# Cross values: one product of 512 columns for the high probabilities, the halves added by VectorE

## What was changed

U's high and low parts are laid side by side in one tensor. Per block of 128 rows the two products of the high probabilities become one of 512 columns, which fills the PSUM bank; the product of the low probabilities with the high U is added to its first half. VectorE then forms x1b in two instructions instead of one.

```diff
-        Uhi, Ulo = s.sb("Uhi", [P, KT, C], F32R), s.sb("Ulo", [P, KT, C], F32R)
+        U = s.sb("U", [P, KT, 2, C], F32R)
...
-            return banks_p[n % 3][:, 0:2 * C], flat(Uhi[:, 2 * n:2 * n + 2]), flat(Ulo[:, 2 * n:2 * n + 2])
+            return banks_p[n % 3][:, 0:2 * C].rearrange("p (q c) -> p q c", c=C), U[:, 2 * n:2 * n + 2, 0], U[:, 2 * n:2 * n + 2, 1]
...
-                        dve.scalar_tensor_tensor(x1b[:, u % 4], bank_o[:, 0:C], tg[:, 0:1],
+                        dve.scalar_tensor_tensor(x1b[:, u % 4], bank_o[:, C:2 * C], tg[:, 0:1],
                                                  flat(XR[:, bass.ds(i, 1)] if not last else XR[:, i:i + 1]),
+                                                 ALU.mult, ALU.add).then_inc(x1_low, 1)
+                        dve.wait_ge(x1_low, i + 1)
+                        dve.scalar_tensor_tensor(x1b[:, u % 4], bank_o[:, 0:C], tg[:, 0:1], x1b[:, u % 4],
                                                  ALU.mult, ALU.add).then_inc(x1_made, 1)
...
-                            for n, (pt, uu) in enumerate(((pThi, Uhi), (pThi, Ulo), (pTlo, Uhi))):
-                                ins = pe.matmul(bank_o[:, 0:C], pt[:, P * q:P * (q + 1)], uu[:, q],
-                                                start=(q == 0 and n == 0), stop=(q == KT - 1 and n == 2))
+                            pe.matmul(bank_o, pThi[:, P * q:P * (q + 1)], flat(U[:, q]), start=(q == 0), stop=False, skip_group_check=True)
+                            ins = pe.matmul(bank_o[:, 0:C], pTlo[:, P * q:P * (q + 1)], U[:, q, 0], start=False, stop=(q == KT - 1),
+                                            skip_group_check=True)
                         ins.then_inc(pv_done, 1)
```

More of the change, by code:

```diff
@@ L220, in cross_attention @@
         pv_done, bias_added, x1_made = s.sem("pv_done"), s.sem("bias_added"), s.sem("x1_made")
+        x1_low = s.sem("x1_low")
         stats_made, mv_made, routed = s.sem("stats_made"), s.sem("mv_made"), s.sem("routed")
@@ L664, in batch_row @@
                                 at = P - 1 + P * q - PW * p
-                                ins = pe.matmul(bank[:, C * j:C * (j + 1)], VBD[:, p, at:at + P], Wo[:, p],
+                                ins = pe.matmul(bank[:, j], VBD[:, p, at:at + P], Wo[:, p],
                                                 start=(p == over[0]), stop=(p == over[-1]))
```

## What the kernel has to compute

```python
# B, N, C = 4, 1024, 256; 16 heads of 64; 77 rows of context
def xattn(x, context, Wq, Wk, Wv, Wo, bo):
    q, k, v = heads(x @ Wq), heads(context @ Wk), heads(context @ Wv)
    attn = softmax(einsum('bhnd,bhmd->bhnm', q, k) * 64 ** -0.5)
    out = einsum('bhnm,bhmd->bhnd', attn, v)
    return join(out) @ Wo + bo

x = x + tanh(g_xattn[0]) * xattn(layernorm(x), ctx_768, Wq, Wk, Wv, Wo, bo)
x = x + tanh(g_ffn[0]) * ffn(layernorm(x))      # windowed attention, and routed tokens with attention of their own
```

## The kernel as it stood

| what | value |
|---|---|
| median of 3 runs | 897.97 us (895.39 to 902.75) |
| profiled execution, its own time | 899.91 us |
| its span in the profile | 898.1 us |
| mean granted TensorE clock | 0.976 |
| TensorE busy | 828.4 us (92%) |
| VectorE busy | 516.2 us (57%) |
| ScalarE busy | 517.9 us (58%) |
| GpSimd busy | 254.6 us (28%) |
| chain that ended last, by engine | PE 77%, DVE 13%, ACT 5%, issue 3% |
| of it, L685 | 13% of the span |

### Its profile

How to read it: one execution, slowest core, us unless ns; L and a number is a source line. 1 busy time by engine, 2 the same in 40 slices (tenths; PEclk the granted TensorE clock), 3 DMA queues, 4 the chain that set the end, 5 groups by cost and what they waited for, 6 DMA issues and landing times.

```text
span 898.1 us, 20074 instructions
## 1 busy us (share of the span) xinstructions
PE 828.4 (92%) x7374; PEld 721.1 (80%) x7374; DVE 516.2 (57%) x1501; ACT 517.9 (58%) x2088; POOL 254.6 (28%) x217
## 2 busy tenths in 40 slices
PE   7999988998999699898899988999899898998995
PEld 6789978997999699777788777887788777886774
DVE  1567876676776566843445344454676654544553
ACT  2677757866885688365664457545565345633331
POOL 1143313322231344103340123401243015654000
PEclk8999999999999899998999999999999999999997
DMA  9611100010010010200011000100011003220000
GB/s 263 222 42 36 36 14 20 28 36 12 24 35 35 1 37 24 72 1 1 26 33 40 1 1 31 38 30 1 2 38 48 13 2 124 72 66 24 7 7 12
DMA packets 31686, 34.92 MB, mean 39 GB/s; under 512 B 4144, under 2 KB 29808, under 8 KB 31600
## 3 DMA queue, kind: packets, MB, share of 16 engines
q1 hardware_dynamic: 29920, 30.80, 10.5%
q0 software_dynamic: 960, 2.62, 0.9%
q10 hardware_dynamic: 720, 0.39, 0.2%
HBM read 16.50 MB, written 13.11 MB: 33 GB/s over the span
## 4 chain that ended last, share of the span: by engine, by line
PE 77%; DVE 13%; ACT 5%; issue 3%; DMA 1%; DVEq 0%; POOL 0%; SPq 0%
PE psum L1263 14%; PE psum L685 13%; PE psum L649 8%; PE psum L1371 6%; PE psum L1294 4%; PE psum L1393 4%; PE psum L1401 3%; PE psum L630 3%; PE psum L1350 3%; ACT cross_probs L402 2%; PE psum L581 2%; PE psum L1301 2%; PE psum L665 2%; PE psum L1646 2%; PE psum L597 2%
## 5 line engine op out<-in xcount | busy, mean ns | idle before, releaser
L402 ACT ACTIVATE cross_probs<-psum,cross_mx 128x77 f32<-128x77 f32 x512 | 159.3, 363 | 59.9 <-DVE cross_mx L490 59.7
L849 POOL TENSOR_TENSOR window_E<-window_E,window_wrc 128x768 f32<-128x768 f32 x64 | 92.6, 1466 | 254.1 <-DVE window_wrc L1179 247.3
L322 POOL TENSOR_TENSOR cross_probs<-cross_probs,cross_rc 128x1232 f32<-128x1232 f32 x32 | 72.4, 2261 | 224.6 <-DVE cross_rc L556 224.6
L402 ACT ACTIVATION_READ_ACCUMULATOR cross_probs<-psum,cross_mx 128x1 f32 x512 | 124.5, 245 | 0.0
L896 ACT ACTIVATE window_E<-psum,window_wmx 128x192 f32<-128x192 f32 x256 | 103.8, 441 | 30.0 <-DVE window_wmx L1129 30.0
L685 PE MATMUL psum<-cross_Uhi,cross_pThi 128*128 128x256 f32 x320 | 93.2, 291 | 5.4 <-DVE cross_pTlo L498 5.4
L685 PE MATMUL psum<-cross_Uhi,cross_pTlo 128*128 128x256 f32 x320 | 90.5, 283 | 0.0
L685 PE MATMUL psum<-cross_Ulo,cross_pThi 128*128 128x256 f32 x320 | 90.5, 283 | 0.0
L685 PEld LDWEIGHTS psum<-cross_Uhi,cross_pThi 128*128 128x128 f32 x320 | 61.1, 191 | 7.2 <-issue 4.9
L920 ACT ACTIVATE window_wpT<-psum 128x512 f32<-128x512 f32 x64 | 34.8, 594 | 55.2 <-PE psum L1350 55.1
L1129 DVE TENSOR_REDUCE window_wmx<-psum 128x4 f32<-128x768 f32 x64 | 58.2, 951 | 13.5 <-PE psum L1301 12.9
(11 more groups left out here) (248 smaller groups left out, 1959.1 us busy)
## 6 DMA issues: line engine op xcount, KB each, us to landing
all_XR<-x SPq DMA_DIRECT2D x4, 1024.0 KB, 13.2
x_rows<-cross_x1b SPq DMA_DIRECT2D x32, 128.0 KB, 1.7
all_XR<-cross_x1b SPq DMA_DIRECT2D x32, 128.0 KB, 2.0
z_rows<-all_XR SPq DMA_DIRECT2D x32, 128.0 KB, 1.7
out<-window_outb SPq DMA_DIRECT2D x32, 128.0 KB, 1.7
window_Wst<-WqkvT SPq DMA_DIRECT2D x1, 1536.0 KB, 6.3
cross_WqT<-xWqT SPq DMA_DIRECT2D x1, 1024.0 KB, 13.8
cross_Wo<-xWo SPq DMA_DIRECT2D x1, 1024.0 KB, 14.7
```

The source lines that it names most:

```text
L322: pool.tensor_tensor(pr, pr, cols(rc[:, t % 2], M), ALU.mult).then_inc(probs_made, 1)
L402: ins = act.activation(probs[:, t % 4, at], banks_s[j][:, M * hd - c0:M * (hd + 1) - c0], ACT.Exp, bias=mx[:, t % 2, hd:hd + 1], accum_out ...
L849: pool.tensor_tensor(e, e, cols(rc[:, t % 2, 4 * g:4 * g + 4], 3 * W), ALU.mult).then_inc(probs_made, 1)
```

## On the chip

Change in run time: +0.62%.

| what | before | after |
|---|---|---|
| median, 20 runs each | 900.05 us (893.77 to 904.92) | 904.96 us (900.56 to 910.04) |
| profiled execution, its span | 898.1 us | 904.9 us |

The ratio is 1.0062, with a 95% interval of 1.004 to 1.0084: slower by 0.6%, clear of noise. The 20 runs of the kernel before have a median 2.1 us higher than the three that stood ahead of the prediction.

A forecast was written before the change was run, and what follows sets the result against it. The prediction took TensorE to bound the kernel where the change acts, with 8.25 us a step. It set 2 to 4 us gained against about 3.5 us lost, a sum close to zero: 898.5 us, range 893 to 904 us.

The forecast's parts named there:

- the extra 0.5 us of VectorE is hidden there: Middle steps: the added VectorE instruction, 0.5 us with handover, fits in 1.1 us before TensorE wants the first low part.
- The gain: Product with U: ten matmuls fewer a tile save 0.06 to at most 0.13 us; 2 to 4 us over 32 tiles.
- the upper bound: Product with U: a fixed part of about 13 ns per matmul, one of three removed, gives at most 0.13 us a tile.
- The lower bound: Product with U: a block goes from 360 ns to 234 + 120 = 354 ns, saving 0.06 us a tile.
- The end of the cross attention: Last three tiles: x1b stands in the chain once per tile, so the added instruction is not hidden; about 1.5 us lost.
- the term for the borders between batch rows: Borders, where VectorE also splits U and G: 0.5 us each, plus about 0.5 us in the first row; 2 us lost.
- The strongest rival named: VectorE's chain has less slack in most steps; 0.5 us shows in all 32 tiles, 16 us, 912 us; slower by over 1%: 0.08.

## Afterwards

### Why the prediction was wrong

The change made the kernel 0.6% slower (900.05 to 904.96 us, ratio 1.0062, 1.004 to 1.0084); the forecast was no change, 898.5 us, at most 904. The main cause is the second VectorE instruction for each tile's new rows, at the borders between batch rows, where VectorE's chain had next to no slack. Over the cross attention (tiles 0 to 31) the kernel took 309.55 us before and 313.34 us after; with the new product but one VectorE instruction it took 306.49 us, and with the old product and the instruction issued twice 317.15 us. A step below is the time from one tile's x1b to the next.

- That TensorE bounds the middle steps, and that the extra 0.5 us of VectorE is hidden there, was right. A middle step went from 8.25 to 8.12 us. With the old product and the doubled instruction it stayed at 8.25 us.
- The gain was forecast as 2 to 4 us, 0.06 to 0.13 us a tile. It is 309.55 - 306.49 = 3.06 us, in the middle of that range: 0.12 us in a middle step, near the upper bound, and 0.06 us or less where TensorE makes G (6.77 for 6.83 us). The lower bound used 234 ns for a product of 512 columns, from another stage (24 in 5.61 us); here one of 512 and one of 256 columns take 3.47 us / 10 = 347 ns together, where three of 256 took 359. At 2.4 GHz their 768 columns are 320 ns, so what is left is 27 ns for two products and 39 for three, 13 ns each. The Trainium skill, page "TensorE: Matmul & The Clock Gate", section "Back-to-back issue gap", gives columns / 2.4 + 2.5 ns for an isolated product at the full clock; by that figure a product saved would be worth, as an estimate, 2.5 ns, 0.8 us over 320 of them. The runs show 3.59 - 3.47 = 0.12 us for ten, 12 ns each, and the measurement decides.
- The end of the cross attention was forecast to lose about 1.5 us. Against the kernel with one instruction the last two steps take 14.04 instead of 13.12 us, and the last tile's second instruction adds 0.52: 1.4 us. Right.
- **The step that failed** is the term for the borders between batch rows, where the added VectorE instruction was to cost "another 0.5 us each, and about 0.5 us more in the first row", 2 us in all. Measured against the kernel with one instruction, the three borders lose 62.16 - 59.82 = 2.34, 60.47 - 58.44 = 2.03 and 46.76 - 45.20 = 1.56 us, 5.9 us in all. (With two instructions at the borders alone the same three lose 1.96, 1.86 and 1.67 us.) The prediction took the slack of the one middle step that it had read, where TensorE works 4.66 us between one product and the next, and counted one delay per border. In the last two steps of a row TensorE makes G (query weights times keys, for the next row) instead of scores and works 1.09 + 1.94 = 3.03 us between products. VectorE needs 3.19 us from the start of x1b to the end of the first low part after the change, and 0.14 us pass to the next product: 3.33 us. Without the second instruction that is 2.81 us, which fits. In the next step the same path takes 197.55 - 194.11 = 3.44 us, 2.92 without the instruction. So these two steps turned from TensorE's to VectorE's, and a border pays in most of its steps, not once. At the second border, step by step, the changed kernel lost 0.37, 0.51, 0.62, 0.46 and 0.07 us against the one with one instruction. The third and fourth of these are the long step in which the rows change over and the first step of the new row. In both, the chain that ended last of the kernel before ran over VectorE's x1b already (at 201.26 and at 229.14 us), so there was no slack to hide in. Why the long step loses more than 0.52 us is not shown; at the third border its length also moves with the clock, by 1.3 us between two executions.
- The strongest rival named, that the 0.5 us shows in all 32 tiles and gives 912 us, did not happen: with two instructions only in tiles 1 to 4 of each row the kernel took 897.06 us against 897.6 before, with two only in tiles 0, 5, 6 and 7 it took 905.01 us.
- Part of the distance between 898.5 and 904.96 us is the baseline. The forecast stood on 897.97 us from three runs; twenty have a median of 900.05. The forecast's ratio was 898.5 / 897.97 = 1.0006, still outside the measured interval. With 897.97 us the measured ratio of 1.0062 would have given 903.5 us, inside the range, by luck and with the same mistake at the borders.

The sum with the right sizes: 3.06 us gained, 5.9 + 1.4 us lost, 4.3 us slower; the medians say 4.9.

### What to carry to other kernels

Moving work from the engine that bounds the kernel to one with 57% busy time is free only where that engine's chain has slack, and the slack is to be read step by step: here it was 1.1 us in the middle steps, 3.03 - 2.81 = 0.2 us and 3.03 - 2.92 = 0.1 us where TensorE had less to do between two products, and nothing where VectorE was in the chain already. A saving of 3.06 us over 32 tiles is used up once six of them fail to hide an added 0.52 us. Where a loop's body is mostly uniform, look first at its first and last iterations: they had all of the loss.

### What the runs showed of the hardware

- A stream of fp32r products, each with its own weight load, costs about 13 ns a product beyond its columns, whether they are of 256 columns alone (30 in 3.59 us) or of 512 and 256 in turn (20 in 3.47 us). It is not the same everywhere: in the windowed attention 24 products of 512 columns took 5.61 us, 234 ns each, 20 ns beyond their columns. The granted clock was 1.00 in all three stretches.
- TensorE's clock changes the length of nearly the same work from one execution to the next by as much as the change moves the whole kernel. The stretch ahead of the first x1b took 61.47 us in the kernel before and 56.50 us in the one with two additions in the middle. Here is its row of the view by stretches for each, before first (stretch, its length, then PE, PEld, DVE, ACT, POOL busy with counts, granted clock, DMA share, GB/s):

```profile
0.00:61.47 61.47, 53.86 (x290) 44.65 (x291) 27.57 (x83) 32.49 (x136) 11.76 (x22) 0.92 0.63 188
```

```profile
0.00:56.50 56.50, 49.79 (x280) 41.62 (x281) 27.46 (x82) 32.25 (x136) 11.77 (x22) 1.00 0.68 205
```

  VectorE's and ScalarE's busy times agree to 0.3 us, while TensorE's goes with the granted clock: 0.92 and 1.00. The ten matmuls fewer are the first tile's product, 20 for 30. Over all six kernels the stretch was 56.5 us at 1.00, 58.0 and 58.5 at 0.97, 59.8 at 0.94, and 61.1 and 61.5 at 0.92.
- At a border TensorE was busy 0.93 of 5 us, and in the next 5 us the granted clock was 0.57, a mix of 1.2 and 2.4 GHz. How soon it came back made 1.3 us of difference between two executions of the same work in one step. A comparison of single profiled spans can't resolve a change of 3 us here; the steps between marks can, all but the one just named.
